# Loop bounds of the counting stage: one read per window of 20 destinations in place of one read per 16 windows

### What does this kernel compute?

```python
def _gin_conv(x, src, dst, eps, wa, ba, wb, bb, n_nodes):
    agg = jax.ops.segment_sum(x[src], dst, num_segments=n_nodes)
    h = (1.0 + eps) * x + agg
    h = jax.nn.relu(h @ wa + ba) @ wb + bb
    return h

x = _layernorm(x + _L0_gnn_ref(x, edge_attr_16, W_msg, b_msg, W_attn, b_attn, src, dst), axis=-1)
# h = relu(_gin_conv(x, ...)); h = _gin_conv(h, ...); log_softmax
x = _layernorm(x + _L1_gnn_ref(x, edge_index, ...), axis=-1)
```

### Which lines change?

TensorE reads one bound before the first window of a group, and then, just ahead of each window's opening product, the end of that window; the end of one window is kept as the start of the next. The group's read of 17 bounds at once is gone.

```diff
-        def window_iters(engine, v):
+        def window_bound(eng, w):
 
-            return nc.values_load_multi_w_load_instructions(win_iter[0:1, bass.ds(WG * v, WG + 1)], [engine], min_val=0,
-                                                            max_val=RT)[1]
+            return eng.value_load(win_iter[0:1, bass.ds(w, 1)], min_val=0, max_val=RT)
...
             def windows(v):
 
-                iters = window_iters(mybir.EngineType.PE, v)
+                past = window_bound(pe, WG * v)
                 for b in range(WG):
                     w = WG * v + b
+                    first, past = past, window_bound(pe, w + 1)
                     ge(pe, win_ev, w - 3)
                     ge(pe, left_past, w - 3)
                     pe.nop(nofuse=True)
                     pe.matmul(bank[b % 4][:, 0:CW], zero_b[:, 0:P], zero_b[:, :], start=True, stop=False)
-                    with pe.Fori(iters[b], iters[b + 1]) as r:
+                    with pe.Fori(first, past) as r:
                         for q in range(EU):
```

### What does the profiler show before the change?

One profiled execution on the slowest core, in us unless ns is written; L12 is line 12 of the kernel. 1 busy time (PEld: TensorE's weight loads), 2 busy tenths in 40 slices (PEclk: granted clock), 3 DMA queues, 4 the chain that ended last, 5 costly groups with the idle time before them and its releaser, 6 DMA issues.

```text
span 3021.0 us, 33003 instructions
## 1 busy us (share of the span) xinstructions
PE 2003.0 (66%) x6500; PEld 798.4 (26%) x6501; DVE 2399.9 (79%) x4773; ACT 757.9 (25%) x1167; POOL 1191.9 (39%) x1017
## 2 busy tenths in 40 slices
PE   0001678887887888776678820466629888787797
PEld 0000233333333333332233300222202222222243
DVE  3543899999899999985669969888889988887800
ACT  2211233333333333332223300233300111111212
POOL 4847677777777777765545500000000000000000
PEclk9999999999999999997889965799969999898988
DMA  3334333333333333322211110466610000000000
GB/s 127 135 115 151 55 64 62 64 72 62 63 63 67 61 62 72 63 52 48 46 49 53 58 68 0 135 183 182 185 26 4 1 1 0 0 0 0 0 1 3
DMA packets 198156, 185.25 MB, mean 61 GB/s; under 512 B 142594, under 2 KB 155729, under 8 KB 196938
## 3 DMA queue, kind: packets, MB, share of 16 engines
q1 hardware_dynamic: 156454, 110.06, 14.0%
q0 software_dynamic: 36816, 41.66, 7.7%
q10 hardware_dynamic: 4832, 33.00, 2.7%
HBM read 107.19 MB, written 78.14 MB: 61 GB/s over the span
## 4 chain that ended last, share of the span: by engine, by line
PE 25%; POOL 22%; issue 19%; DMA 16%; DVE 14%; DVEq 2%; ACT 1%; SPq 1%; ACTq 0%; POOLq 0%
POOL h_stage L528 19%; PE quad L785 13%; DMA md<-group_sums 4%; PE quad L823 3%; DMA edge_rows<-h_stage 2%; POOL blk_f L574 2%; PE bank L686 2%; DVE mt L1308 2%; PE bank L753 2%; DMA blk_f<-edge_rows,est_i 2%; DMA h_stage<-in_x,src_ring 2%; DVE em L1236 2%; PE quad L781 1%; DMA wf<-in_L_gnn_b_msg 1%; PE quad L786 1%
## 5 line engine op out<-in xcount | busy, mean ns | idle before, releaser
L528 POOL DMA_INDIRECT h_stage<-in_x,src_ring x784 | 902.8, 1152 | 239.0 <-issue 234.1
L686 PE MATMUL bank<-em,identf 128*128 128x512 f32 x1776 | 917.5, 620 | 89.7 <-ACT spb L929 89.0
L1236 DVE TENSOR_TENSOR em<-quad,blk_f 128x1024 f32<-128x1024 f32 x444 | 526.6, 1217 | 144.6 <-PE quad L676 93.8
L785 PE MATMUL quad<-hot_key,hot_lo 128*128 128x500 bf16 x1260 | 460.5, 401 | 31.3 <-DVE hot_key L1406 1.3
L1406 DVE TENSOR_SCALAR hot_key<-iota_key,key_s 128x500 bf16<-128x500 f16 x1260 | 437.0, 347 | 0.0
L686 PEld LDWEIGHTS bank<-em,identf 128*128 128x128 f32 x1776 | 322.1, 196 | 352.5 <-issue 252.8
L1405 DVE TENSOR_SCALAR hot_lo<-iota_lo,lo_s 128x128 bf16<-128x128 f16 x1260 | 315.6, 250 | 75.9 <-PE quad L785 75.3
L676 PE MATMUL quad<-wst,eft 100*128 100x512 bf16 x888 | 271.8, 411 | 36.3 <-DVE em L1236 36.0
L918 ACT ACTIVATE em<-em 128x1024 f32<-128x1024 f32 x222 | 231.3, 1055 | 158.8 <-DVE em L1281 152.1
L1244 DVE TENSOR_TENSOR em<-em 128x1024 f32<-128x1024 f32 x222 | 270.3, 1218 | 0.0
L1281 DVE TENSOR_TENSOR em<-em,spb 128x1024 f32<-128x1024 f32 x222 | 261.2, 1218 | 0.0
(11 more groups left out here) (265 smaller groups left out, 1801.1 us busy)
## 6 DMA issues: line engine op xcount, KB each, us to landing
md<-group_sums SPq DMA_DIRECT2D x136, 384.0 KB, 3.1
group_sums<-spb SPq DMA_DIRECT2D x111, 384.0 KB
edge_rows<-rows_f ACTq DMA_DIRECT2D x8, 3222.7 KB
h_stage<-in_x,src_ring POOLq DMA_INDIRECT x784
ef_in<-in_edge_attr ACTq DMA_DIRECT2D x8, 781.2 KB
edge_rows<-h_stage SPq DMA_DIRECT2D x97, 64.0 KB, 4.3
fence<-fence_d SPq DMA_DIRECT2D x1, 3840.2 KB, 11.6
blk_f<-edge_rows,est_i POOLq DMA_INDIRECT x97, 3.6
```

Source lines behind the costliest of these rows:

```text
L528: pool.indirect_dma_start(h_stage[:, k, j, :], None, x, bass.IndirectOffsetOnAxis(ap=src_ring[:, c % 2, n % HCH, j:j + 1], axis=0)).then_i ...
L686: mm = pe.matmul(bank[5][:, :], identf[:, :], em[:, b, j, :, :, :].rearrange("p i a o -> p (i a o)"), start=(j == 0), stop=(j == G - 1))
L785: pe.matmul(bank[b % 4][:, 0:CW], hot_lo[:, q, :], hot_key[:, q, :], start=False, stop=False).then_inc(hot_used, 1)
L1236: dve.tensor_tensor(em[:, b, 2 * q:2 * q + 2, :, :, :].rearrange("p j i a o -> p j i (a o)"), quad[:, 2 * q % 4:2 * q % 4 + 2, :].rearrang ...
```

### How long did it take before?

| | |
|---|---|
| median of 3 runs | 3019.33 us (3015.91 to 3021.27) |
| profiled execution: its own time, its span | 3022.87 us, 3021.0 us |
| VectorE busy, share of the span | 2399.9 us, 79% |
| TensorE busy, share of the span | 2003.0 us, 66% |
| counting products L785, 1260 of them | 460.5 us, 401 ns each |
| one-hot tiles L1405 and L1406, 1260 each | 315.6 us and 437.0 us; 250 ns and 347 ns each |

### Faster or slower?

Run time went up by 1.3%.

| | before | after |
|---|---|---|
| median | 3017.62 us (4 runs) | 3056.9 us (4 runs, 3052.17 to 3061.43) |
| ratio | | 1.0133, 95% interval 1.0107 to 1.0159 |
| span of the profiled execution | 3021.0 us | 3052.6 us |
| counting stage, start of the first to start of the last one-hot tile of L1405 | 2252.9 to 2861.9: 609.0 us | 2245.1 to 2890.2: 645.1 us |

The kernel is slower by 1.3%, 39 us. The stage grew by 36.1 us. Of the rest of the two profiled spans, what lies ahead of the stage was 7.8 us shorter and what lies behind it 3.3 us longer. The change touches neither, and over all five kernels profiled here the stage began anywhere from 2239.3 to 2252.9 us.

What follows compares the result with a forecast made beforehand. The prediction took VectorE to set the counting stage's pace, 530 us plus waits for TensorE. Reads adding 94 us against 75 us of waits removed made it 19 us slower: 3038 us, range 3000 to 3068 us.

Steps and rivals of the forecast that it cites:

- VectorE sets the pace at 0.42 us per product: Counting stage: VectorE's pace for a pair of one-hot tiles, 0.42 us per product; 1260 products make 530 us.
- Removed: about 75 us of stops: Ten group heads and borders soon after: VectorE's 19 waits for TensorE to use a buffer, 75.3 us, would go.
- Added: 94 us: Single reads before opening products: 150 ordinary borders at about 0.55 us, 82 us, and ten two-read heads at 1.2 us, 12 us.
- 0.62 us for a read: TensorE's queue before an opening product: one bound's read takes 0.62 us; SyncE's like read reaches its check after 0.6 us.
- Under 0.1 us is spare at a border: Border between windows: TensorE goes back to back, three buffers let VectorE run on 1.27 us; under 0.1 us is spare.
- The way to the other side: Borders: read holds queue only 0.4 us or load overlaps closing product; border about 0.3 us, time about 3000 us.

### Why was the prediction right, and which term was too small?

The change made the kernel slower by 39 us because TensorE's queue now reads each bound at the border between two windows, where it has next to nothing to spare. There the reads cost the counting stage some 116 us, and the stops at the group heads that they replaced had cost 80 us. With the same 170 reads, but those of the borders moved between two products of the window before, the kernel took 2989.27 us against 3056.9 us, so the place of the read is the cause.

The forecast was 19 us slower, 3038 us: the direction and the mechanism were right, the size was half of what was measured.

Point by point:

- *VectorE sets the pace at 0.42 us per product, and the stage is 530 us of that plus stops.* This held. After the change the stage took 645.1 us and VectorE's own instructions took as long as before (0.25 and 0.34 us).
- *Removed: about 75 us of stops at the ten group heads and soon after them.* Nearly: the stage before was 609.0 us long, some 80 us over 1260 x 0.42 us. Some 77 us of this are stops, from the start of one tile to the next; the recorded waits, 75.3 us, leave out the overlap of its instructions that VectorE loses at each stop. The other 3 us are its pace, nearer to 0.422 us. The stops soon after the heads, 6.7 us, have a cause that the forecast does not name: in most of them TensorE's granted clock was at 0.50 to 0.66, behind a stop of some 7 us.
- *Added: 94 us, by 150 borders of 0.55 us and ten heads of 1.2 us.* The mechanism was right and this term too small: 150 borders of 0.66 us make 99 us and nine heads of 1.88 us make 17 us, 116 us with hardly anything for the first window, and 3 us of it again the pace. 116 less 80 us is 36 us, the measured growth of the stage, where 19 us were forecast. Added and removed were both taken too low, by 22 and 5 us, and in the difference the smaller miss offsets a part of the larger.
- *The mis-sized step is 0.62 us for a read, taken from SyncE's reads.* That counted from the start of the load to the check. Seventeen such reads in a row, put at the head of the group, followed each other at 0.77 us, of which the recorded parts (load, address, unpacking, check) are 0.30 + 0.05 + 0.15 + 0.02 = 0.52 us. The other 0.25 us of each read lie between the recorded instructions, and no run shows what fills them. The Trainium skill says of the profile (Perfetto Trace Analysis, Per-instruction lifecycle) that of an instruction which the sequencer handles alone only the execution is reported, not the fetch ahead of it or the semaphore update behind it; the trace agrees in so far as these 0.25 us have no record. The address is probably a part of the excess: in the first group, where it is a constant, the opening product came 0.76 us after the closing one as a mean, in the looped groups 0.90 us; no run changed the address alone. Why a head costs 1.88 us, more than two reads of 0.77 us, is open.
- *Under 0.1 us is spare at a border.* This held: from before to after, the distance from closing to opening product grew from 0.25 to 0.89 us as a mean of the 150 borders, and the loss of a border from 0.09 to 0.66 us, so about 0.07 us was spare.
- *The way to the other side, a read that holds the queue for 0.4 us or overlaps the closing product, 3000 us.* Half of its condition came about, and its price did not. At one border the closing product began at 2594.39 us, the load at 2594.5 us and the check at 2595.1 us: the load does overlap the closing product of 0.38 us, but the read outlasts it, and such a border lost 0.66 us and not 0.3 us. The load alone took 0.30 us. The Trainium skill states a floor of about 600 ns for a `tensor_load` (DMA: Bandwidth & Descriptors, Latency and other measured facts); the load here is half of that, and the measurement decides.

The waits that the trace puts down to ScalarE, 73.8 us, were not the cause. With eight PSUM banks in place of four, so that TensorE asked for a copy long finished, the kernel took 3056.33 us, the same, and the trace still showed 75.7 us under that name. Nor was it the many short stops as such: with the single reads all put at the group heads the kernel took 3073.07 us, more than with the reads at the borders.

### What carries over to other kernels?

Spreading a long stop over many places gains only what each place can cover, here about 0.07 us of a read of 0.77 us: first read from the timeline how far the consumer may fall behind there before the producer's buffers are full, and set against it the whole time that the step holds the queue, from one start to the next and not the sum of its recorded parts. A load of a run-time value is better placed where the queue waits anyway, one turn ahead of its use; here this took the kernel from 3056.9 to 2989.27 us. And a releaser named by the trace that ends at the same moment as another step in the queue is to be tried by an experiment, not believed.

### What did the runs show of the hardware?

- Reading one run-time value into TensorE's queue took 0.77 us from one to the next, load, address, unpacking and check together. Reading 17 consecutive values by one load took about 0.38 us each; the load itself grew from 0.30 to only 1.38 us.
- In TensorE's queue a register load does not run beside what comes behind it: the next product stood still for all of it, 13.03 us behind 17 reads. It does run beside the product ahead of it: at one border the load began 0.1 us after the closing product of 0.38 us.
- A stop of some 7 us cost more than its own length. Behind one of 6.71 us TensorE's granted clock was 0.50 of full, its products lasted 0.62 us in place of 0.37 us, and the next border took 0.42 us in place of 0.23 us.
